# Cross attention with 8-wide heads: how the softmax sums' reciprocals are spread over partitions, and where GpSimd loads the mask rows

### What is the reference?

```python
q = (h @ q_w + q_b).reshape(B, T, H, HD).transpose(0, 2, 1, 3)      # T=100, H=16, HD=8
k = (enc @ k_w + k_b).reshape(B, S, H, HD).transpose(0, 2, 1, 3)    # S=1444
v = (enc @ v_w + v_b).reshape(B, S, H, HD).transpose(0, 2, 1, 3)
attn = jnp.einsum('bhtd,bhsd->bhts', q, k) * scale
attn = jnp.where(enc_mask[:, None, None, :], neg, attn)             # block 3 only
attn = jax.nn.softmax(attn, axis=-1)
ca = jnp.einsum('bhts,bhsd->bhtd', attn, v).transpose(0, 2, 1, 3).reshape(B, T, C)
```

### Which lines change?

The buffer of the reciprocals grows from 4x4 to 4x128 values per partition. VectorE reads each of the 16 sums 32 times through a stride of zero and writes 512 reciprocals. TensorE then spreads them by four matmuls with 128 output partitions; before there were sixteen with 32 output partitions each, whose weights were read through a stride of zero. On GpSimd, the block that loads the mask rows in the third layer (n == 2) stands ahead of the wait for qleft and the building of Qleft.

```diff
-        rec = sb("rec", [S, 4, 4], F32, e8c)
+        rec = sb("rec", [S, 4, 128], F32, e8c)
...
                     if s == RECIP + 1:
                         wait(pe, "rec8", go, 1)
                         for e in range(4):
-                            for j in range(4):
-                                last = pe.matmul(PS[32 * j:32 * j + 32, 3, S * e:S * (e + 1)],
-                                                 rec[:, e, j:j + 1].broadcast_to([S, 32]), ident[0:S, 0:S],
-                                                 start=True, stop=True, skip_group_check=True)
+                            last = pe.matmul(PS[:, 3, S * e:S * (e + 1)], rec[:, e, :], ident[0:S, 0:S],
+                                             start=True, stop=True)
                         last.then_inc(sem("bcast8"), 1)
...
                 if out and s == RECIP:
                     wait(dve, "sums8", go, 1)
-                    dve.reciprocal(rec[:, :, :], PS[0:S, 3, GQ:GQ + 16].rearrange("p (e j) -> p e j", j=4))\
+                    dve.reciprocal(rec[:, :, :].rearrange("p e (j d) -> p (e j) d", d=32),
+                                   PS[0:S, 3, GQ:GQ + 16].unsqueeze(2).broadcast_to([S, 16, 32]))\
                        .then_inc(sem("rec8"), 1)
...
-                if i == -1:
-                    pool.wait_ge(sem("qleft_in"), 16 * 13 * (n + 1))
-                    settle(pool)
-                pool.tensor_tensor(Qleft[pp][0:99, :].rearrange("p (g e) -> p g e", g=4),
-                                   qleft[0:99, i + 1, :].unsqueeze(1).broadcast_to([99, 4, 16]),
-                                   mask4[0:99, :].unsqueeze(2).broadcast_to([99, 4, 16]), ALU.mult)\
-                    .then_inc(sem("qbd_built"), 1)
                 if n == 2:
                     if not isinstance(i, int) or i >= 0:
                         pool.wait_ge(sem("mask_loaded"), 32 * (i + 1))
...
                     pool.dma_start(Kleft[(i + 1) % 2][98:99, :], cmask_d[bass.ds(i + 1, 1), 0, :].bitcast(U8))\
                         .then_inc(sem("mask_loaded"), 16)
+                if i == -1:
+                    pool.wait_ge(sem("qleft_in"), 16 * 13 * (n + 1))
+                    settle(pool)
+                pool.tensor_tensor(Qleft[pp][0:99, :].rearrange("p (g e) -> p g e", g=4),
+                                   qleft[0:99, i + 1, :].unsqueeze(1).broadcast_to([99, 4, 16]),
+                                   mask4[0:99, :].unsqueeze(2).broadcast_to([99, 4, 16]), ALU.mult)\
+                    .then_inc(sem("qbd_built"), 1)
```

### Where does the old version spend its time?

One profiled execution on the slowest core, in us unless ns is written; L12 is line 12 of the kernel. 1 busy time (PEld: TensorE's weight loads), 2 busy tenths in 40 slices (PEclk: granted clock), 3 DMA queues, 4 the chain that ended last, 5 costly groups with the idle time before them and its releaser, 6 DMA issues.

```text
span 2228.7 us, 38752 instructions
## 1 busy us (share of the span) xinstructions
PE 2079.6 (93%) x14912; PEld 1474.9 (66%) x14912; DVE 1304.0 (59%) x2373; ACT 1188.6 (53%) x3220; POOL 394.7 (18%) x305
## 2 busy tenths in 40 slices
PE   6899998999899999999999988999999985999998
PEld 4666665565677777777765666666666664666665
DVE  5676761342677777777742666767713645667651
ACT  2466664561666666666643624565640720665664
POOL 5000000131222212211001650101000751001000
PEclk9999998999999999999999988999989987999999
DMA  4425322001000000000001034343200023243310
GB/s 112 104 61 113 71 52 90 1 1 31 21 22 11 22 11 21 12 22 1 1 1 50 1 72 106 75 103 80 51 1 33 1 65 68 62 103 81 82 31 8
DMA packets 28614, 103.43 MB, mean 46 GB/s; under 512 B 11083, under 2 KB 11919, under 8 KB 28047
## 3 DMA queue, kind: packets, MB, share of 16 engines
q1 hardware_dynamic: 27919, 100.72, 19.5%
q0 software_dynamic: 512, 0.23, 0.1%
HBM read 33.34 MB, written 0.41 MB: 15 GB/s over the span
## 4 chain that ended last, share of the span: by engine, by line
PE 76%; DVE 9%; ACT 6%; DMA 3%; issue 3%; SPq 2%; POOL 1%; ACTq 0%; DVEq 0%; POOLq 0%
PE PS L577 10%; PE PS L305 10%; PE PS L1085 9%; PE PS L1103 9%; PE PS L620 9%; PE PS L1070 6%; PE PS L486 5%; DVE mx L678 4%; PE PS L329 3%; ACT PT L643 3%; PE PS L516 3%; PE PS L496 3%; PE PS L795 2%; PE PS L815 1%; DMA Qbd<-nmTl 1%
## 5 line engine op out<-in xcount | busy, mean ns | idle before, releaser
L678 DVE TENSOR_REDUCE mx<-PS 128x1 f32<-128x482 f32 (+1 forms) x936 | 560.0, 648 | 245.5 <-PE PS L486 192.2
L643 ACT ACTIVATE PT<-PS 128x400 f32<-128x400 f32 (+1 forms) x1152 | 500.8, 516 | 297.8 <-PE PS L577 297.6
L577 PE MATMUL PS<-Qbd,Kcat 128*128 128x400 f32 (+1 forms) x1152 | 404.6, 391 | 19.3 <-ACT PT L643 16.0
L486 PE MATMUL PS<-Kcat,Qbd 128*128 128x482 f32 (+1 forms) x864 | 370.0, 445 | 41.5 <-POOL Qbd L693 19.5
L577 PEld LDWEIGHTS PS<-Qbd,Kcat 128*128 128x128 f32 (+1 forms) x1152 | 213.7, 187 | 158.2 <-ACT PT L643 118.6
L1158 DVE TENSOR_REDUCE mx<-PS 128x1 f32<-128x482 f32 (+3 forms) x312 | 205.2, 658 | 151.7 <-PE PS L1085 151.0
L1126 ACT ACTIVATE P<-PS,shift 128x482 f32<-128x482 f32 (+1 forms) x288 | 189.6, 659 | 75.5 <-DVE shift L1162 75.5
L620 PE MATMUL PS<-PT,Vaug 128*32 128x200 f32 (+1 forms) x4608 | 228.1, 339 | 0.0
L1133 ACT ACTIVATE Ph<-PS 128x512 fp32r<-128x512 f32 (+4 forms) x312 | 179.1, 577 | 85.7 <-PE PS L1070 84.2
L486 PEld LDWEIGHTS PS<-Kcat,Qbd 128*128 128x128 f32 x864 | 165.5, 196 | 86.8 <-issue 31.0
L1167 DVE TENSOR_TENSOR Pl<-PS,Ph 128x512 fp32r<-128x512 f32 (+4 forms) x312 | 205.3, 660 | 10.2 <-ACT Ph L1133 9.5
(11 more groups left out here) (156 smaller groups left out, 2789.5 us busy)
## 6 DMA issues: line engine op xcount, KB each, us to landing
Kcat<-kh SPq DMA_DIRECT2D x192, 180.5 KB, 3.9
Kcat<-kl SPq DMA_DIRECT2D x96, 180.5 KB, 5.2
ctxT<-in_ctxT SPq DMA_DIRECT2D x24, 541.5 KB, 4.5
Kleft<-kh SPq DMA_DIRECT2D x192, 45.1 KB
raw<-in_ctxN SPq DMA_DIRECT2D x8, 576.0 KB, 3.7
Kleft<-kl SPq DMA_DIRECT2D x96, 45.1 KB
raw<-in_ctxT SPq DMA_DIRECT2D x8, 541.5 KB, 4.2
WF<-in_wf SPq DMA_DIRECT2D x1, 4096.0 KB, 13.5
```

What stands on the lines that cost most here:

```text
L486: last = pe.matmul(out, Qbd[r][:, t // 3, q0:q0 + 128], Kcat[r][:, t // 3, part], start=True, stop=True)
L577: pe.matmul(PS[0:TC[c], 4 + k % 3, 0:GQ], Kcat[po][:, g, TO[c]:TO[c] + TC[c]], Qbd[po][:, g, :], start=True, stop=True).then_inc(sem("st8" ...
L643: act.activation(pt_of(c)[0:TC[c], GQ * g:GQ * (g + 1)], PS[0:TC[c], 4 + k % 3, 0:GQ], ACT.Exp, scale=S8).then_inc(sem("exp8"), 1)
L678: dve.tensor_reduce(mx8[0:rows, u // 3, u % 3:u % 3 + 1], PS[0:rows, u % 3, 0:MC[u % 3]], AX.X, ALU.max).then_inc(sem("max_read8"), 1)
```

### How fast was the old version?

| | |
|---|---|
| median of 3 runs | 2223.57 us (2222.44 to 2227.68) |
| the profiled execution | 2230.58 us, its span 2228.7 us |
| TensorE busy | 2079.6 us (93%) |
| VectorE busy | 1304.0 us (59%) |
| ScalarE busy | 1188.6 us (53%) |
| GpSimd busy | 394.7 us (18%) |
| chain that ended last | PE 76%, DVE 9%, ACT 6%, DMA 3% |

### What was predicted before the run?

TensorE, nearly always busy where the change acts, was taken to set the time. 2223.6 + 48 (21 batches) + 9 (last batch of each of three layers) - 14 (mask rows) = 2267 us, range 2236 to 2296.

### What happened to the run time?

The kernel now needs 4.8% more time.

The changed kernel takes 2333.12 us (median of 4 runs, 2329.63 to 2335.86), the kernel before 2225.62 us (4 runs, 2222.44 to 2228.35) in the same comparison: the ratio is 1.0483, 95% interval 1.0459 to 1.0507. The change costs 107.5 us. The profiled execution of the changed kernel has a span of 2334.1 us.

The account below looks back on a forecast made before the run.

Parts of the forecast that it names:

- the mask rows: Third layer's start: mask rows issued at 1837.6 us, TensorE starts at about 1840.5 us, 14 us less, once.
- the spreading: Cross attention, each batch: four full-width matmuls take about 1.25 us where sixteen 32-wide ones take 0.89 us, +0.35 us.
- the wait for the reciprocal: Each of 24 cross-attention batches: TensorE waits for the 512-wide reciprocal, 2.6 us more.
- the absorbed part: In 21 of 24 batches, TensorE's idle 0.64 us for the maximum rows' DMA absorbs part, leaving 2.3 us each, 48 us.
- The price of the reciprocal: VectorE's RECIPROCAL in cross attention: 5.2 ns per value from two sizes, so 512 wide takes 2.8 us.
- a rival in which VectorE writes the repeated reciprocals at its ordinary pace: Cross attention: near 1 ns a value, 0.5 us more mostly hidden, about 2214 us; chance small (faster by over 0.3%: 0.13).
- a quarter of the instructions bought nothing: Cross-attention spreading: four matmuls in place of sixteen; fewer instructions buy nothing.

### Why was the prediction wrong?

The forecast was 2267 us, the change took 2333.1 us. The direction was right, and so was this part of the mechanism: the reciprocal is dear per value, TensorE waits for it in every batch, and the mask rows give a little back. The forecast loss was two and a half times too small, 43 us against the measured 107.5 us.

**Main cause.** VectorE's RECIPROCAL on 512 values per partition takes 3.34 us where 16 values took 0.24 us, TensorE stands at its place in the fixed list meanwhile, and its clock then falls to half. With the wide reciprocal alone, matmuls and mask rows as before, the kernel took 2329.0 us against 2223.9 us. With a copy of the same 512 values in its place, 0.67 us long, the changed kernel took 2233.4 us. Whether the wait would be hidden if the spreading stood later in the list was not tested.

**The step that failed: the clock was left out of the sum.** The forecast counted the wait for the reciprocal as so many microseconds of idling, and everything behind it at the old speed. In the changed kernel the 3.3 us with only 0.23 us of matmuls are followed by 6.6 us at a granted clock of 0.50 (1.2 GHz). With 14 matmuls without use put into each wait the clock behind it stayed at 1.00 and the kernel took 2268.9 us, 64.3 us less, or 2.7 us for each of 24 batches. The Trainium skill says of this in "TensorE: Matmul & The Clock Gate", "What's actually happening", that the engine is throttled by default and activity releases the throttle; by that rule, the traces agree: 0.50 behind the idle wait, 1.00 behind the filled one. Not every microsecond of the 64.3 was lost by the change: in the kernel before, the granted clock already fell behind 7 of the 24 reciprocals, in all three layers, and with the filled wait it fell behind none. With the copy it fell behind 13 of 24, so the length of the wait is not all that counts. As an estimate, the forecast missed 64 us (107.5 - 43), the terms below explain 13 us of it (13 for the reciprocal, 8 for the absorbed part, 6 less for the spreading, 2 less for the mask rows), and some 51 us are left for the clock and for what no run separates.

**The price of the reciprocal was a sixth too low.** The forecast drew a line through 4 values read from SBUF, the working memory, and 16 from PSUM, where TensorE writes (178 and 241 ns), 5.2 ns a value, and got 2.8 us. Between 16 and 512 values the slope is (3341 - 241) / 496 = 6.25 ns, and the instruction takes 3.34 us. Over 24 batches the 0.5 us make 13 us. That the operation is dear at all was right: a copy with the same operands took 669 ns. The forecast had a rival in which VectorE writes the repeated reciprocals at its ordinary pace, some 0.5 us more; a copy keeps such a pace (0.67 us), a reciprocal does not. The Trainium skill says in "VectorE: DVE Perf Modes", "First, the fixed hardware budget", that a reciprocal is an iterated divide with a repeat count of 8; taken as eight cycles of the 0.96 GHz that the same page gives, that would be an estimated 8.3 ns a value. The traces agree that it costs far more than a copy, but they show 6.25 ns, and the measurement decides.

**The absorbed part was taken from one step and counted 21 times.** The forecast let TensorE's idle 0.64 us for the maximum rows' DMA, seen at 1976 us in the third layer, swallow part of the loss in 21 batches, 14 us in all. The list of waits of the kernel before has this wait of TensorE 9 times with 7.4 us in total, six of them in the third layer; after the change it is 1.4 us. So 6 us were absorbed. The two lines (total us, times, longest us), before and after:

```profile
PE PS L486 <- DMA Qbd<-nmTl: 7.4, 9, 1.6
PE PS L486 <- DMA Qbd<-nmTl: 1.4, 2, 0.9
```

**The spreading.** The forecast had 0.35 us more for four full-width matmuls in place of sixteen narrow ones. It took that from eight of the same shape in the layer norm at 377.6 us, a row of weight loads in a stretch with a granted clock of 0.74. With the clock up the four cost 0.09 us more than the sixteen (0.91 and 0.82 us from their start to the next unit), so a quarter of the instructions bought nothing, as the forecast said. At half clock the four took 1.72 us and the sixteen 1.48 us. Of the whole change, 18 us are neither in the wide reciprocal alone nor in the mask rows alone, and this explains only some 6 us of them (0.24 us for each of 24 batches).

**The mask rows.** The forecast had 14 us less, once, with the rows landing 2.9 us after the first issue as before. With the mask rows moved and nothing else, the kernel was 15.6 us faster (2208.3 us, ratio 0.9934, interval 0.9917 to 0.9950). That the number came out so close is partly luck: TensorE started 6.6 us after the first issue (1829.31 to 1835.90), so the start gained 11.1 us and not 14, and the other 4.5 us came later in the layer, unforeseen. The mask rows are the good half of this change.

### What carries over to other kernels?

Take reciprocals of as few values as there are and repeat them afterwards: the sixteen matmuls that repeated them by a stride of zero in the weights took 0.82 us, no more than the four on repeated values (0.91 us), while a wide RECIPROCAL pays 6.25 ns for each copy. When a change makes TensorE wait, count the clock too: here a wait of 3.2 us cost a further 2.7 us behind it, and matmuls without use in the wait won 64 us back, part of which the kernel before had lost already. Before an idle time is counted as slack in every round, look up how often it stands in the list of waits, and in which layer.

### What did the runs show of the hardware that was not expected?

- RECIPROCAL, 100 partitions from PSUM: 235 ns for 16 values, 3335 ns for 512; COPY with the same 512-wide operands: 669 ns. The price per value is higher between 16 and 512 (6.25 ns) than between 4 and 16 (5.2 ns, the 4 read from SBUF), so the small sizes gave too low a price here.
- TensorE's clock fell behind a far shorter gap as well: with the copy, behind an idle 0.5 us of matmuls (0.9 us of weight loads), the granted clock of the next 6.55 us was 0.74, and it fell behind 13 of the 24 copies. Two short phases of little work ahead of it, the 4-column matmuls that form the sums and two score units, may share in this; no run separates them.
- TensorE started later behind the mask rows' DMA when it was issued early, while SyncE's loads were under way: from the start of the last issue to TensorE's first unit 4.8 us (1920.75 to 1925.56) in the changed kernel and 5.9 us (1829.99 to 1835.90) with the rows moved alone, where it was 2.2 us (1852.80 to 1855.04) before. The DMA share in these stretches was 0.57, 0.51 and 0.09; that the other loads cause the delay was not tested.
